# Rotating queries and keys in a local attention: one DVE instruction for both sines and one for both cosines

**Trace summary.** How to read it: one execution, slowest core, us unless ns; L and a number is a source line. 1 busy time by engine, 2 the same in 40 slices (tenths; PEclk the granted TensorE clock), 3 DMA queues, 4 the chain that set the end, 5 groups by cost and what they waited for, 6 DMA issues and landing times.

```text
span 519.0 us, 13813 instructions
## 1 busy us (share of the span) xinstructions
PE 480.6 (93%) x5324; PEld 354.1 (68%) x5324; DVE 442.9 (85%) x935; ACT 334.9 (65%) x775; POOL 256.3 (49%) x232
## 2 busy tenths in 40 slices
PE   7678999999988789999999999979999999999992
PEld 3345666666665466777777789847777777878992
DVE  6757789988789999999999867699999999995775
ACT  3545465555544676878888764557888888886351
POOL 4486978898435335243342333334243342422476
PEclk9999999999999999999999999999999999999998
DMA  5500000000000011121121202001021321210002
GB/s 168 144 1 3 1 2 2 2 1 3 2 1 22 22 28 39 24 49 43 30 47 27 49 19 74 1 21 45 22 47 37 83 46 26 49 43 15 4 11 71
DMA packets 21838, 17.19 MB, mean 33 GB/s; under 512 B 9699, under 2 KB 17293, under 8 KB 21773
## 3 DMA queue, kind: packets, MB, share of 16 engines
q1 hardware_dynamic: 21772, 16.31, 12.8%
HBM read 5.69 MB, written 1.05 MB: 13 GB/s over the span
## 4 chain that ended last, share of the span: by engine, by line
PE 45%; POOLq 20%; DVE 13%; issue 11%; POOL 5%; ACT 3%; DVEq 1%; DMA 1%; SPq 0%; ACTq 0%
POOLq L481 18%; PE wide L1539 7%; PE wide L1685 6%; PE bank L1650 4%; PE wide L1565 4%; PE wide L1629 4%; PE wide L1598 4%; PE bank L1539 3%; DVE b_ra L1150 2%; PE bank L1640 2%; DVE b_qk_rot L876 2%; PE wide L1616 2%; PE bank L1616 2%; PE wide L1695 2%; ACT b_p L755 2%
## 5 line engine op out<-in xcount | busy, mean ns | idle before, releaser
L480 POOL TENSOR_TENSOR b_rn<-b_ss,power 128x16 f32<-128x16 f32 x32 | 93.4, 2919 | 154.4 <-DVE b_ss L1143 154.4
L755 ACT ACTIVATE b_p<-wide,b_mx 128x128 f32<-128x128 f32 x256 | 69.5, 382 | 44.7 <-DVE b_mx L1166 44.7
L480 POOL TENSOR_TENSOR a_rn<-a_ss,power 128x64 f32<-128x64 f32 x7 | 76.7, 10952 | 14.8 <-DVE a_ss L944 14.8
L1539 PE MATMUL wide<-b_wqkv,hT 128*128 128x512 f32 x126 | 66.4, 616 | 3.8 <-DVE b_ra L876 2.9
L1403 PEld LDWEIGHTS wide<-a_f 64*128 64x128 f32 x768 | 45.4, 187 | 12.9 <-issue 11.5
L1403 PE MATMUL wide<-a_f 64*128 64x128 f32 x768 | 51.5, 280 | 2.3 <-DVE a_S L876 1.9
L624 ACT ACTIVATE a_S<-wide 128x512 f32<-128x512 f32 x32 | 19.1, 597 | 42.9 <-PE wide L1403 42.9
L1565 PEld LDWEIGHTS wide<-ident,b_qk_rot 128*128 128x128 f32 x256 | 29.0, 141 | 25.6 <-DVE b_qk_rot L876 15.8
L1685 PE MATMUL wide<-c_hT,c_w 128*128 128x256 f32 x192 | 46.4, 380 | 0.0
L876 DVE TENSOR_TENSOR a_S<-wide,causal 128x1024 f32<-128x1024 f32 x32 | 38.9, 1217 | 6.8 <-PE wide L1403 6.8
L1166 DVE TENSOR_REDUCE b_mx<-wide 128x8 f32<-128x1024 f32 x32 | 39.0, 1218 | 5.4 <-PE wide L1598 4.2
(11 more groups left out here) (167 smaller groups left out, 1109.1 us busy)
## 6 DMA issues: line engine op xcount, KB each, us to landing
b_vb<-b_v SPq DMA_DIRECT2D x64, 130.0 KB, 2.4
b_wqkv<-L_ffn_wqkv SPq DMA_DIRECT2D x2, 768.0 KB, 5.2
result<-xn SPq DMA_DIRECT2D x8, 128.0 KB, 1.8
xs<-xs SPq DMA_DIRECT2D x32, 31.8 KB
c_w<-L_ffn_w SPq DMA_DIRECT2D x4, 170.5 KB
x<-L_attn_x SPq DMA_DIRECT2D x1, 512.0 KB, 6.1
b_wo<-L_ffn_wo SPq DMA_DIRECT2D x2, 256.0 KB, 6.3
x<-L_attn_x SPq DMA_DIRECT2D x2, 128.0 KB, 2.3
```

The source lines that it names most:

```text
L480: G.tensor_tensor(out, x, power[:, 0:1].broadcast_to(list(out.shape)), ALU.pow)
L755: last = nc.scalar.activation(b_p[:, h], wide[2][:, h * KEYS:(h + 1) * KEYS], ACT.Exp, bias=b_mx[:, h:h + 1], scale=-1.0)
L1539: return T.matmul(out, hT[:, i // UPS % 2, at:at + P], b_wqkv[:, a * INNER:(a + 1) * INNER], start=True, stop=True)
```

**Timings so far.**

| what | before |
|---|---|
| median of 3 runs | 520.72 us (520.08 to 520.72) |
| profiled execution | 520.75 us, span 519.0 us |
| TensorE matmul (PE) | 480.6 us busy (93% of the span) |
| VectorE (DVE) | 442.9 us busy (85%), 935 instructions |
| ScalarE (ACT) | 334.9 us busy (65%) |
| GpSimd (POOL) | 256.3 us busy (49%) |
| chain that ended last | PE 45%, POOL's queue 20%, DVE 13%, issue 11% |

**Task.**

```python
# 8 batches x 256 tokens x 128 channels, f32; 8 heads of 64, windows of 64
x = x + layernorm(linear_attention(layernorm(x), ...))
y = layernorm(x)
for l in range(2):                       # _layer
    h = shift_token(y)
    q, k, v = split(h @ wqkv[l], 3)      # each [tokens, 8 * 64]
    q = l2norm(q) * q_scale;  k = l2norm(k) * k_scale
    q = q * cos * scale + rotate_half(q) * sin * scale
    k = k * cos / scale + rotate_half(k) * sin / scale
    y = y + local_attention(q, k, v) @ wo[l]
    h = layernorm(shift_token(y)) * ln_g + ln_b
    a, g = split(h @ w1 + b1, 2)
    y = y + (a * gelu(g)) @ w2 + b2
x = x + layernorm(y)
```

**Change tried.** Paired rotation instructions and one semaphore.

The query's and the key's sine, two instructions on 128x512 elements each, become one on 128x1024 (`b_sines`), and so do the cosines (`b_cosines`). The sines used to run keys first, the cosines queries first. Tile 0 of each layer, whose queries and keys lie in other homes, keeps the single instructions. In place of `q_rot` and `k_rot` there is one semaphore, `rot`, with two counts for a tile, and four for tile 0 of a layer. TensorE waits on it for both projections, so the next queries may start once the sines and cosines of both are done.

```diff
+        def rots(tiles):
+            return 2 * tiles + 2 * (tiles > 0) + 2 * (tiles > STEPS_B)
...
+                def b_cosines(i):
+                    at, parts = l * UPS + i % UPS, "p (a h d) -> p a h d"
+                    dve.wait_ge(rot_ready, l * STEPS_B + i)
+                    mult(b_ra[:].rearrange(parts, a=2, d=DIM), wide[1][:].rearrange(parts, a=2, d=DIM),
+                         t_cos[:, at].unsqueeze(2).broadcast_to([P, 2, HEADS, DIM])).then_inc(rot, 1)
+
+                def b_sines(i):
+                    at, parts = l * UPS + i % UPS, "p (a h b d) -> p a h b d"
+                    dve.wait_ge(rot_sum, l * STEPS_B + i)
+                    mult(b_rb[:].rearrange(parts, a=2, h=HEADS, b=2),
+                         wide[1][:].rearrange(parts, a=2, h=HEADS, b=2)[:, :, :, ::-1],
+                         t_sin[:, at].rearrange("p a (b d) -> p a b d", b=2).unsqueeze(2).broadcast_to(
+                             [P, 2, HEADS, 2, DIM // 2])).then_inc(rot, 1)
...
                 def b_rotated(i):
                     m = l * STEPS_B + i
-                    dve.wait_ge(q_rot, 2 * m + 2)
-                    dve.wait_ge(k_rot, 2 * m + 2)
+                    dve.wait_ge(rot, rots(m + 1))
...
                 def b_step(k):
                     if 0 <= k - 1 < TILES:
-                        b_cosine(k - 1, 0)
-                        b_cosine(k - 1, 1)
+                        b_cosines(k - 1)
...
                     if k < TILES:
                         b_squared_norms(k)
-                        b_sine(k, 1)
-                        b_sine(k, 0)
+                        if l and k == 0:
+                            b_sine(k, 1)
+                            b_sine(k, 0)
+                        else:
+                            b_sines(k)
...
                 def b_queries(i):
...
-                        pe.wait_ge(q_rot, 2 * m)
+                        pe.wait_ge(rot, rots(m))
...
                 def b_keys(i):
...
-                        pe.wait_ge(k_rot, 2 * (l * STEPS_B + i))
+                        pe.wait_ge(rot, rots(l * STEPS_B + i))
```

More of the change, by code:

```diff
@@ L264, in build @@
         b_rn_ready = sem("b_rn_ready")
-        q_rot = sem("q_rot")
-        k_rot = sem("k_rot")
+        rot = sem("rot")
         rot_sum = sem("rot_sum")
@@ L1126, in b_cosine @@
                     mult(b_ra[:, here].rearrange(heads, d=DIM), qk_home(l, i, a).rearrange(heads, d=DIM),
-                         t_cos[:, at, a].unsqueeze(1).broadcast_to([P, HEADS, DIM])).then_inc(k_rot if a else q_rot, 1)
+                         t_cos[:, at, a].unsqueeze(1).broadcast_to([P, HEADS, DIM])).then_inc(rot, 1)
                 def b_sine(i, a):
@@ L1136, in b_sine @@
                          t_sin[:, at, a].rearrange("p (b d) -> p b d", b=2).unsqueeze(1).broadcast_to(
-                             [P, HEADS, 2, DIM // 2])).then_inc(k_rot if a else q_rot, 1)
+                             [P, HEADS, 2, DIM // 2])).then_inc(rot, 1)
+                def b_cosines(i):
[10 more added lines that the diff above has]
+                             [P, 2, HEADS, 2, DIM // 2])).then_inc(rot, 1)
                 def b_squared_norms(i):
@@ L1297, in _ @@
                     b_squared_norms(1)
-                    b_sine(1, 1)
-                    b_sine(1, 0)
+                    b_sines(1)
                     a_projected(last)
@@ L1533, in b_input_turned @@
                     elif l == 0 and i == 2:
-                        pe.wait_ge(q_rot, 2)
+                        pe.wait_ge(rot, rots(1))
                     T.transpose(hT_home(l, i), xc[:, i], ident[:]).then_inc(hT_ps, 1)
@@ L1767, in _ @@
                     b_step(k)
-                pe.wait_ge(k_rot, 2 * (l + 1) * STEPS_B)
+                pe.wait_ge(rot, rots((l + 1) * STEPS_B))
                 c_normed(m1)
```

**After the run.** Run time stayed within half a per cent, down by 0.17%.

The kernel after takes 519.70 us (median of 22 runs, 519.28 to 520.39) against 520.62 us before (22 runs, 520.06 to 521.35). The ratio is 0.9983, with a 95% interval of 0.9977 to 0.9989: it is 0.9 us faster (0.6 to 1.2 us).

The account below looks back on a forecast made before the run. TensorE and DVE were taken as both nearly full, with DVE on the chain in about five steps of layer 0: 1.0 us saved less 0.2 us for the later release, 0.8 us gained, 519.9 us (518.2 to 521.4 us).

Parts of the forecast that it names:

- Who sets the step: Attention loop: DVE on the chain in about five steps of layer 0, TensorE from 210.31 us on, where savings buy nothing.
- What a pair saves: Sine and cosine pairs: 0.06 to 0.14 us each, about 0.2 us a tile, 1.0 us ceiling in layer 0.
- The later release: Next tile's query projection waits some 0.6 us longer, mostly absorbed by the wait for the rotated tile; 0.2 us taken off.
- The strongest rival: Release binds in ten or so level steps of both layers: about 523.7 us; slower by over 0.2% had chance 0.16.
- the case held likeliest: Whole kernel: time within 0.2% of before, chance 0.48, against 0.36 for faster and 0.16 for slower.

**Why the prediction was right in its time, and where two of its terms were off.**

The main cause: the paired instructions give back 0.12 to 0.14 us of DVE time a tile, and only seven tiles, 1 to 5 of layer 0 and 1 and 2 of layer 1, stand where the work behind them waits for DVE. With the pairs in eight of the 30 tiles, those seven and tile 3 of layer 1, the kernel took 519.98 us; with the pairs in the other 22 it took 520.80 us, against 520.69 us for the kernel before beside them. The whole change took 519.70 us against 520.62 us. That tile 3 adds nothing, and how the gain divides between the layers, is read from the traces alone.

- **Who sets the step.** The prediction read from the chain of waits that DVE leads in about five steps of layer 0 and TensorE afterwards. That holds. From 212 to 270 us and from 362 to 440 us TensorE is busy throughout before and after, and the 0.66 and 1.29 us less of DVE work there shorten nothing: DVE's waits for TensorE ahead of the maximum of the attention scores grew from 4.2 to 7.2 us over the kernel. The prediction missed the start of layer 1: tiles 1 and 2 gave another 0.25 us.
- **What a pair saves.** The prediction allowed 0.06 to 0.14 us for each pair from spacings on the chain and then took 0.2 us for a tile, 1.0 us in layer 0, and some 6 us of DVE time in all. The trace after shows the lower end: a pair took 1.20 us from start to start and its single instruction takes 1.13 us, 0.07 us less. Between the sum of squares of tile 1 and the maximum behind the cosines of tile 5, the five tiles gave 0.58 us in place of 1.0 us, and DVE's busy time fell by 3.1 us in all (442.9 to 439.8 us). This term was mis-sized, since 1.28 us, one of the pair figures, is a whole duration and includes the overlap with the next instruction, which starts 1.20 us after the pair (195.06 against 193.86 us). The prediction also took the sines, the cosines and the maximum to stand back to back; in that step two other DVE instructions (0.51 us of the chain) lie between the sines and the cosines.
- **The fixed part of an instruction.** By durations, two halves of 680 ns against 1214 ns save 0.146 us. The Trainium skill's page "VectorE: DVE Perf Modes", in the section "The TRN2 errata — SBUF-src ops pay a fixed extra latency per instruction", gives an fp32 tensor_tensor add of N elements as (N+151)/0.96 ns; for 512 and 1024 elements that makes an estimate of 691 and 1224 ns. The trace's multiplications agree with it within 2% (680 and 1214 ns). Back to back, only half of the 0.146 us is on the engine's timeline, for the next instruction starts up to 0.08 us before the recorded end of the one before it.
- **The later release.** The prediction took 0.2 us off because the next tile's query projection waits for both cosines. The times show no cost: with the single instructions kept and only the one semaphore and its release in place, the kernel took 520.73 us against 520.69 us (between 0.3 us faster and 0.6 us slower). Its trace is 0.12 us longer in the five steps of layer 0, so whether it costs something up to the predicted 0.2 us stays open. The waits for the cosines grew from 2.9 to 5.4 us, and the waits for the rotated tile behind them fell from 6.2 to 3.3 us. The release moved a wait that TensorE would have had some instructions later.
- **The strongest rival.** That the release binds in about ten level steps and costs 4 us, to end at 523.7 us, did not happen; in those steps TensorE is busy throughout after the change too, so it finds the cosines done when it comes to the query projection.
- **One semaphore.** One wait fewer ahead of the rotated sum gave no time that shows: with the one semaphore and single instructions the kernel took 520.73 against 520.69 us. That run has the later release too, so a small gain of the one could hide a small cost of the other; its trace shows neither beyond 0.1 us or so. In one place, tile 0 of layer 1, it started the sum 0.06 to 0.07 us sooner behind the last cosine (0.78 us before), and DVE then waited that much longer for TensorE. The Trainium skill's page "VectorE: DVE Perf Modes", section "The DRAIN you can't avoid", reports that eight copies with a semaphore after each took as long as eight with one after the last. The kernel's time agrees with that; the trace of that one place does not, by the 0.06 to 0.07 us.
- **The time.** 0.58 us in layer 0 and 0.25 us in layer 1 make 0.83 us, against a measured 0.9 us (0.6 to 1.2 us). The forecast of 519.9 us, a gain of 0.8 us, was near it because an oversized saving, a cost that the times do not show and an overlooked gain in layer 1 offset each other: its mechanism held, its terms less so, and that they offset each other this closely was luck. The gain of 0.17% lies within 0.2%, the case held likeliest.

**What to carry to other kernels.**

Merging two instructions was worth the start-to-start spacing that it saved (0.07 us a pair), not the difference of their durations (0.146 us), and only in the steps where their engine leads the chain (7 of 30): count those steps before counting instructions. A semaphore shared by two consumers makes the first of them wait for the last producer; look for a later wait of the same consumer on the same producer's engine, which can absorb the delay. Here 2.5 us more of the one wait came with 2.9 us less of the other.

**What was not expected of the hardware.**

- Neighbouring DVE instructions overlap enough to hide about half of what an extra one costs: two instructions of 512 elements against one of 1024 differ by 0.146 us in summed durations and by 0.07 us from start to start.
- The longer multiplication reads both PSUM banks through a pattern with a broadcast and swapped halves, and takes 1213 to 1214 ns, as long as the plain 1024-element sum from SBUF (1215 ns).
